# Quarter-size weight casts, a split output projection, scan operands as first states and three smaller moves in a Mamba and mixture-of-experts kernel

## The edit

It has five parts.

- **Casts.** Each of the 32 casts of an expert matrix (2 MB of bf16) becomes four of 512 KB. One is issued at nearly every step from 9 on, where one matrix was issued at every fourth.
- **Output projection.** `op` of 16 matmuls becomes the tasks `opa` and `op` of 8 each. Each waits for its own half of the weights, and the two count 8 and 8 where the plan cuts a step's tasks in two.
- **First states.** In quarters 1 to 3 the first of the two states in a scan starts from the kept state `h_last` as the scan's initial operand, and its decay at position 0 is now computed. Only the second still gets its start through a one-column matmul into PSUM. The decay at position 0 for that is computed for eight groups at a time, no longer for each group.
- **Carry.** The last three columns of the quarter before enter the convolution by three narrow matmuls with the late taps. They were copied ahead of the new columns.
- **Second norm.** Of the first three quarters the sums of two row blocks are combined on GpSimd, and ScalarE computes the reciprocal root for two blocks at once. The shift by the mean leaves `x2`; it is kept in `nm` and added by the last norm's bias.

```diff
+
+
+CAST_STEPS = [n for n in range(9, 256) if not 60 <= n < 66 and not 124 <= n < 130][:128]
...
+                p.put(p.pe, n, "opa", q - 1, i // 4, i % 4)
                 p.put(p.pe, n, "op", q - 1, i // 4, i % 4)
                 p.put(p.act, n + 1, "ev_op", q - 1, i // 4, i % 4)
...
-                p.put(p.act, n, "norm2", q - 1, tb)
+                if tb % 2 == 0:
+                    p.put(p.pool, n - 1, "var", q - 1, tb)
+                    p.put(p.act, n, "norm2", q - 1, tb)
+                    p.put(p.pool, n + 1, "nm", q - 1, tb)
...
+            if q >= 1:
+                for h in range(2):
+                    n = o - 3 + 5 * h
+                    if h == 0:
+                        p.put(p.dve, n - 1, "dt0", q)
+                        p.put(p.act, n, "dt0", q)
+                    p.put(p.dve, n, "a0", q, h)
+                    p.put(p.act, n + 1, "a0", q, h)
+                    p.put(p.dve, n + 2 - (h == 0), "x0", q, h)
...
-COST = {"op": 16, "xproj": 16, "xin": 8, "zin": 8, "w1": 8, "w2": 8, "comb": 10, "conv": 4}
+COST = {"opa": 8, "op": 8, "xproj": 16, "xin": 8, "zin": 8, "w1": 8, "w2": 8, "comb": 10, "conv": 4}
...
-        a0 = sb("a0", (128, 2, NS))
-        dt0 = sb("dt0", (128, 1))
-        x0 = sb("x0", (128, 2, NS), F16)
+        dt0 = sb("dt0", (128, NG))
+        x0 = sb("x0", (128, NG, NS), F16)
...
+            def var(q, tb):
+
+                mv = mv2[:, tb:tb + 2, :]
+                g.wait_ge(a_fev, od.f[("op", q, 1, tb + 1)] + 1)
+                link(g.tensor_add(mv[:, :, 0:2], mv[:, :, 4:8:2], mv[:, :, 5:8:2]))
+                link(g.tensor_scalar(mv[:, :, 2], mv[:, :, 0], -1.0 / D, None, AL.mult))
+                link(g.tensor_mul(mv[:, :, 0], mv[:, :, 2], mv[:, :, 2]))
+                g.tensor_sub(mv[:, :, 1], mv[:, :, 1], mv[:, :, 0]).then_inc(g_var, 1)
+
+            def keep_nm(q, tb):
+
+                mv = mv2[:, tb:tb + 2, :]
+                g.wait_ge(a_n2, 2 * q + tb // 2 + 1)
+                g.tensor_mul(nm[:, 4 * q + tb:4 * q + tb + 2], mv[:, :, 2], mv[:, :, 3]).then_inc(g_nm, 1)
...
-                if step % 4 == 1 and 8 < step and step not in (61, 65, 77, 81) and n_cast < 32:
-                    e, wi = (15 + n_cast // 2) % 16, n_cast % 2
+                if step in CAST_STEPS and n_cast < 128:
+                    e, wi, a, c = (15 + n_cast // 8) % 16, n_cast // 4 % 2, n_cast // 2 % 2, n_cast % 2
                     src = (s_w1, s_w2)[wi] if e == 15 else (e_w1, e_w2)[wi][e]
                     g.wait_ge(v_hc, step)
-                    g.dma_start(scr_e[e, wi], src).then_inc(d_ce[n_cast >= 2], 16)
+                    g.dma_start(scr_e[e, wi, a][:, 2048 * c:2048 * (c + 1)], src[a][:, 2048 * c:2048 * (c + 1)]
+                                ).then_inc(d_ce[n_cast >= 8], 16)
                     n_cast += 1
...
-                if q >= 1:
-                    v.wait_ge(v_hcp, 64 * (q - 1) + 4 * g + 4)
-                    v.tensor_mul(x0[:, s_ % 2, :], a0[:, s_ % 2, :], h_last[:, g, :])
                 v.tensor_mul(wdt[:, s_ % 2, :], dtv[:, s_ % 2, :], xr[:, xs(q, g), :]).then_inc(v_wdt, 1)
 
+            def dt0_in(q):
+
+                v.wait_ge(d_dtr, 16 * (q + 1))
+                v.scalar_tensor_tensor(dt0[:], k_dtw, dtr[:, 0:1], k_dtb, AL.mult, AL.add).then_inc(v_dt0, 1)
+
+            def a0_in(q, h):
+
+                v.wait_ge(a_dt0, 3 * q - 2 + h)
+                v.tensor_mul(rkc[:, 0:128].rearrange("p (g n) -> p g n", n=NS), k_a[:, 8 * h:8 * h + 8, :],
+                             dt0[:, 8 * h:8 * h + 8].unsqueeze(2).broadcast_to((128, 8, NS))).then_inc(v_dt0, 1)
+
+            def x0_mul(q, h):
+
+                v.wait_ge(a_dt0, 3 * q - 1 + h)
+                v.wait_ge(v_hcp, 64 * (q - 1) + 32 * h + 32)
+                v.tensor_mul(x0[:, 8 * h:8 * h + 8, :], x0[:, 8 * h:8 * h + 8, :], h_last[:, 8 * h:8 * h + 8, :]
+                             ).then_inc(v_x0, 1)
+
...
                 k, e = n // 2, n % 2
+                g, at = k // 4 % 16, 4 * (k % 4) + 2 * e
+                first = h_last[:, g, at:at + 1] if k >= 64 else 0.0
                 if k >= 3 and e == 0:
                     v.wait_ge(p_y, k - 2)
                 v.tensor_tensor_scan(hv[:, k % 3, 2 * e:2 * e + 2].rearrange("p n t -> p (n t)"),
                                      av[:, k % 2, 2 * e:2 * e + 2].rearrange("p n t -> p (n t)"),
-                                     XB[e][:].rearrange("p n t -> p (n t)"), 0.0,
+                                     XB[e][:].rearrange("p n t -> p (n t)"), first,
                                      AL.mult, AL.add).then_inc(v_scan, 1)
...
-                mv = mv2[:, tb, :]
+
                 if q == NQ - 1:
+                    mv = mv2[:, tb, :]
                     s.wait_ge(v_s2, tb + 1)
-                    rstd(mv)
-                    wait_xt(x_n)
-                    s.activation(xt[:, x_n % 2, :], xt[:, x_n % 2, :], ACT.Identity, bias=mv[:, 2:3]).then_inc(a_n2, 1)
+                    chain(s.activation(mv[:, 3:4], mv[:, 1:2], ACT.Ln, bias=EPS))
+                    chain(s.activation(mv[:, 3:4], mv[:, 3:4], ACT.Exp, scale=-0.5))
+                    s.activation(nm[:, 4 * q + tb:4 * q + tb + 1], mv[:, 3:4], ACT.Identity, scale=mv[:, 2:3]).then_inc(a_n2, 1)
-                chain(s.activation(mv[:, 0:1], mv[:, 4:5], ACT.Identity, scale=-1.0 / D))
-                chain(s.activation(mv[:, 2:3], mv[:, 5:6], ACT.Identity, scale=-1.0 / D, bias=mv[:, 0:1]))
-                chain(s.activation(mv[:, 0:1], mv[:, 2:3], ACT.Square))
-                chain(s.activation(mv[:, 0:1], mv[:, 0:1], ACT.Identity, scale=-1.0, bias=mv[:, 6:7]))
-                chain(s.activation(mv[:, 1:2], mv[:, 0:1], ACT.Identity, bias=mv[:, 7:8]))
-                rstd(mv)
-                wait_xt(x_n)
-                s.activation(xt[:, x_n % 2, :], xt[:, x_n % 2, :], ACT.Identity, bias=mv[:, 2:3]).then_inc(a_n2, 1)
+                s.wait_ge(g_var, 2 * q + tb // 2 + 1)
+                mv = mv2[:, tb:tb + 2, :]
+                chain(s.activation(mv[:, :, 3], mv[:, :, 1], ACT.Ln, bias=EPS))
+                s.activation(mv[:, :, 3], mv[:, :, 3], ACT.Exp, scale=-0.5).then_inc(a_n2, 1)
...
+                chain(s.activation(mv[:, 3:4], mv[:, 1:2], ACT.Ln, bias=EPS))
+                chain(s.activation(mv[:, 3:4], mv[:, 3:4], ACT.Exp, scale=-0.5))
+                if n < 12:
+                    s.wait_ge(g_nm, n // 2 + 1)
+                chain(s.activation(mv[:, 2:3], mv[:, 3:4], ACT.Identity, scale=mv[:, 2:3], bias=nm[:, n:n + 1]))
...
-                if q == 0 and g == 0:
-                    s.wait_ge(k_dia, 1)
-                chain(s.copy(upre[:, n % 2, 0:3], carry[:, g, 0:3]))
                 wait_f(("xin", q, g))
-                s.copy(carry[:, g, 0:3], fbk(("xin", q, g))[:, T - 3:T])
-                s.copy(upre[:, n % 2, 3:T + 3], fbk(("xin", q, g))[:]).then_inc(a_fev, 1)
+                s.copy(carry[:, (q + 1) % 2, g, 0:3], fbk(("xin", q, g))[:, T - 3:T])
+                s.copy(upre[:, n % 2, 0:T], fbk(("xin", q, g))[:]).then_inc(a_fev, 1)
...
+                if 1 <= q < NQ - 1 and half == 0 and tb % 2 == 0:
+                    s.wait_ge(g_nm, 2 * q - 1 + tb // 2)
...
                 chain(s.activation(dte[:], dtr[:], ACT.Exp, scale=k_dtw[:, g:g + 1], bias=k_dtb[:, g:g + 1]))
-                if q >= 1:
-                    chain(s.activation(dt0[:], dte[:, 0:1], ACT.Ln, bias=1.0))
-                    s.activation(a0[:, s_ % 2, :], k_a[:, g, :], ACT.Exp, scale=dt0[:, 0:1])
                 s.activation(dtv[:, s_ % 2, :], dte[:], ACT.Ln, bias=1.0).then_inc(a_dt, 1)
+
+            def dt0_ln(q):
+
+                s.wait_ge(v_dt0, 3 * q - 2)
+                chain(s.activation(dt0[:], dt0[:], ACT.Exp))
+                s.activation(dt0[:], dt0[:], ACT.Ln, bias=1.0).then_inc(a_dt0, 1)
+
+            def a0_exp(q, h):
+
+                s.wait_ge(v_dt0, 3 * q - 1 + h)
+                s.activation(x0[:, 8 * h:8 * h + 8, :].rearrange("p g n -> p (g n)"), rkc[:, 0:128], ACT.Exp
+                             ).then_inc(a_dt0, 1)
...
-                    inst = s.activation(av[:, k % 2, m, 1:T], dtv[:, s_ % 2, 1:T], ACT.Exp,
+                    c = int(s_ < 16 or m % 2)
+                    inst = s.activation(av[:, k % 2, m, c:T], dtv[:, s_ % 2, c:T], ACT.Exp,
                                         scale=k_a[:, s_ % 16, 4 * j + m:4 * j + m + 1])
                 inst.then_inc(a_a, 1)
...
-                for k in range(4):
-                    inst = t.matmul(ps[:], w[:, k * 128:(k + 1) * 128], upre[:, n % 2, k:k + T],
-                                    start=(k == 0), stop=(k == 3))
+                for k in (3, 2, 1, 0):
+                    tap, late = w[:, k * 128:(k + 1) * 128], 3 - k
+                    if late and q >= 1:
+                        t.matmul(ps[:, 0:late], tap, carry[:, q % 2, g, k:3], start=False, stop=False)
```

(95 more changed lines are left out.)

2 lines of the change are left out of this document (removed).

## The program it belongs to

```python
x = x + _layernorm(_L0_attn_ref(_layernorm(x, axis=-1), ...), axis=-1)
x = x + _layernorm(_L0_ffn_ref(_layernorm(x, axis=-1), ...), axis=-1)

# _L0_attn_ref: d_inner 2048, 16 states for each inner feature
xz = jnp.einsum('bld,de->ble', x, in_proj_w)
x_, z = jnp.split(xz, 2, axis=-1)
xc = lax.conv_general_dilated(xc, conv_w, ..., padding=[(d_conv - 1, 0)], feature_group_count=d_inner)  # 4 taps
x_ = jax.nn.silu(jnp.transpose(xc + conv_b[None, :, None], (0, 2, 1)))
bcd = jnp.einsum('ble,ep->blp', x_, x_proj_w)
Bm, C, dt = bcd[..., :16], bcd[..., 16:32], jax.nn.softplus(bcd[..., -1:] * dt_w + dt_b)
dA = jnp.exp(dt[..., None] * -jnp.exp(A_log))
dBx = (dt * x_)[..., None] * Bm[:, :, None, :]
h = dA_t * h + dBx_t                      # over the 2048 positions
y_t = jnp.einsum('bdn,bn->bd', h, C_t)
y = (y + x_ * D) * jax.nn.silu(z)
return jnp.einsum('ble,ed->bld', y, out_proj_w)

# _L0_ffn_ref: a shared expert and the best 3 of 15 experts
shared = jax.nn.relu(xt @ sW1 + sb1) @ sW2 + sb2
h = jax.nn.relu(jnp.einsum('nd,edh->neh', xt, eW1) + eb1)
ye = jnp.einsum('neh,ehd->ned', h, eW2) + eb2
return shared + jnp.einsum('ned,ne->nd', ye, cw)
```

## Baseline

| quantity | before |
|---|---|
| time, median of 3 runs | 2421.34 us (2400.58 to 2474.61) |
| the profiled execution: span of its slowest core | 2422.7 us |
| spans of the 8 cores | 2398.2 to 2422.7 us |
| TensorE busy, weight loads | 1796.0 us (74%), 1041.7 us |
| VectorE busy | 1643.3 us (68%) |
| ScalarE busy | 1559.6 us (64%) |
| GpSimd busy | 295.3 us (12%) |
| scans on the traced core | start of the first near 105 us, of the last at 1858.2 us |

### Profiler output for the unedited kernel

The page is one execution under the profiler, slowest core; times in us unless marked ns, Lnnn a source line. Parts: engine busy times, 40 slices in busy tenths (PEclk is TensorE's granted clock), DMA queues, the critical chain, the costliest instruction groups (busy, mean ns, idle before and its releaser), DMA issues.

```text
span 2422.7 us, 40627 instructions; the slowest of 8 cores (2398.2 to 2422.7 us)
## 1 busy us (share of the span) xinstructions
PE 1796.0 (74%) x12872; PEld 1041.7 (43%) x12872; DVE 1643.3 (68%) x1605; ACT 1559.6 (64%) x2832; POOL 295.3 (12%) x339
## 2 busy tenths in 40 slices
PE   3774666677777576777687878589899667489995
PEld 1332333333444233334444544365566245166661
DVE  1496899999788699985987998688999310300003
ACT  5765767666986676577868876877886333244442
POOL 0000000020002001100020140014222021022220
PEclk9877798789879787788898988789999889799997
DMA  9589686536564676666331441436555457799966
GB/s 200 160 124 157 98 136 119 103 98 169 160 123 77 107 139 120 146 137 165 85 101 60 157 157 63 149 110 154 196 193 212 153 162 228 270 300 306 301 233 217
DMA packets 80862, 384.22 MB, mean 159 GB/s; under 512 B 21101, under 2 KB 29933, under 8 KB 52872
## 3 DMA queue, kind: packets, MB, share of 16 engines
q0 software_dynamic: 24576, 171.14, 33.7%
q1 hardware_dynamic: 56072, 210.40, 27.6%
HBM read 412.03 MB, written 123.64 MB: 221 GB/s over the span
## 4 chain that ended last, share of the span: by engine, by line
PE 35%; DVE 20%; issue 17%; DMA 13%; ACT 12%; POOL 1%; DVEq 1%; ACTq 0%; SPq 0%; another core or an unknown queue 0%; POOLq 0%
DVE ahv L1209 13%; PE ps_r L1668 6%; PE ps_b L1781 5%; DMA scr_y<-ysc,sinfo 5%; PE ps_y L1797 4%; PE ps_b L1840 3%; ACT ahv L1525 3%; PE ps_r L1706 3%; PE ps_r L1840 3%; PE ps_b L1825 3%; DVE ahv L1225 3%; PE ps_r L1825 2%; DMA wr<-scr_out 2%; PE ps_r L1682 2%; DMA dg<-scr_dg 2%
## 5 line engine op out<-in xcount | busy, mean ns | idle before, releaser
L1209 DVE TENSOR_TENSOR_SCAN ahv<-ahv,ps_b 128x1024 f16<-128x1024 f16 x512 | 1158.8, 2279 | 208.3 <-PE ps_b L1781 182.5
L1525 ACT ACTIVATE ahv<-ds,kc 128x511 f16<-128x511 f16 x1024 | 678.5, 713 | 305.4 <-DVE ahv L1209 298.0
L1781 PE MATMUL ps_b<-bcrep,wbt 128*128 128x128 f16 x4096 | 359.6, 232 | 221.8 <-DVE ahv L1209 213.0
L1781 PEld LDWEIGHTS ps_b<-bcrep,wbt 128*128 128x128 f16 x4096 | 282.2, 104 | 309.8 <-issue 285.5
L1797 PE MATMUL ps_y<-ahv,km 128*128 128x512 f16 x1024 | 314.5, 437 | 59.3 <-DVE ahv L1225 54.6
L1225 DVE TENSOR_TENSOR ahv<-ahv,bcrep 128x2048 f16<-128x2048 f16 x256 | 311.9, 1219 | 0.0
L1668 PE MATMUL ps_r<-xlnT,wr 128*128 128x512 bf16 x896 | 244.9, 423 | 67.1 <-ACT zr L1400 20.5
L1086 DVE BATCH_NORM_STATS2 bst<-ps_r 128x6 f32<-128x512 f32 x6 | 4.2, 698 | 370.8 <-PE ps_r L1854 370.7
L1668 PEld LDWEIGHTS ps_r<-xlnT,wr 128*128 128x128 bf16 x896 | 92.8, 107 | 190.6 <-issue 114.1
L1797 PEld LDWEIGHTS ps_y<-ahv,km 128*128 128x128 f16 x1024 | 92.8, 104 | 175.8 <-issue 127.1
L1840 PE MATMUL ps_r<-wa,hT 128*128 128x512 bf16 x544 | 139.9, 404 | 14.9 <-ACT hT L1484 13.8
(11 more groups left out here) (231 smaller groups left out, 2398.0 us busy)
## 6 DMA issues: line engine op xcount, KB each, us to landing
scr_e<-e_w POOLq DMA_DIRECT2D x30, 2048.0 KB, 15.8
wa<-scr_e POOLq DMA_DIRECT2D x56, 1024.0 KB, 6.9
wr<-scr_in SPq DMA_DIRECT2D x24, 1024.0 KB, 7.5
wa<-scr_e SPq DMA_DIRECT2D x24, 1024.0 KB, 14.0
bcrep<-scr_e SPq DMA_DIRECT2D x20, 1024.0 KB, 26.5
xt<-x SPq DMA_DIRECT2D x30, 512.0 KB, 5.6
wr<-scr_out SPq DMA_DIRECT2D x14, 1024.0 KB, 7.2
bcrep<-scr_bc SPq DMA_DIRECT2D x16, 512.0 KB, 5.3
```

The source lines that it names most:

```text
L1209: v.tensor_tensor_scan(hv[:, k % 3, 2 * e:2 * e + 2].rearrange("p n t -> p (n t)"), av[:, k % 2, 2 * e:2 * e + 2].rearrange("p n t -> p (n ...
L1525: inst = s.activation(av[:, k % 2, m, 1:T], dtv[:, s_ % 2, 1:T], ACT.Exp, scale=k_a[:, s_ % 16, 4 * j + m:4 * j + m + 1])
L1781: inst = t.matmul(XB[e][:, m, b * 128:(b + 1) * 128], wbt[:, s_ % 2, b * 128:(b + 1) * 128], dia[:, at, b * 128:(b + 1) * 128], start=True ...
```

## On the chip

The edit saved 1.4% of the run time.

The kernel after took 2381.32 us (median of 4 runs) where the kernel before took 2419.86 in the same runs. The ratio is 0.9857, with a 95% interval of 0.9817 to 0.9896: 1.4% faster, and inside the forecast's range.

What follows compares the result with a forecast made beforehand. VectorE's scans were taken to set the scan stage's pace, so only its waits and its own work could be won. 18 - 4 + 5 + 12 + 5 = 36 us off 2421 gave 2385 us, range 2335 to 2430.

Steps and rivals of the forecast that it cites:

- ScalarE's lighter work is off the path: Scan stage: ScalarE's lighter work, such as 14.8 us of small exponentials, wins nothing; scans wait for ScalarE only 7.8 us.
- the 182.5 us that the forecast booked as scans' waits for TensorE: Scan stage: VectorE's 51 waits for scan inputs that TensorE builds, out of 208.3 us idle ahead of the scans.
- TensorE's one-column matmuls, put at 18 us: Quarters 1 to 3: TensorE loses 384 of 768 matmuls, 66 us; counted only in 51 waits, about 18 us gained.
- 5 us net on VectorE: Scan stage: VectorE loses 48 products, 8.4 us, and gets 15 small operations, some 3 us; 5 us net gained.
- Shorter casts and the split wait, put at 12 us: TensorE's waits for output and convolution weights, 12.4 and 17.9 us: shorter casts and split wait win back about 12 us.
- the even cut, at 5: Projection cut between a step's two halves: evens TensorE's lead but leaves its sum; given 5 us.
- The way to end slower, pieces that delay the quarters' weights: Cast pieces keep DMA queues full at weight fetches; waits of 12.4 and 17.9 us nearly triple, time 2480 us.
- The carry by matmuls, put at 25 us on TensorE: 144 narrow carry matmuls of 173 ns, mostly in steps where VectorE is last; 4 us taken off the gain.

## Review

### Why the time came out as forecast, for another reason

The forecast was 2385 us and the time 2381, but the sum reached that figure by terms that did not hold; that they came out so near was luck. The main cause of the gain is a part that the forecast had put off the path: the second norm no longer shifts the rows of x on ScalarE. With that norm back on ScalarE and all else as after, the kernel took 2426.4 us, 1.0081 of the time before in the same runs, and the scan stage ended 43.6 us later on the mean of 8 cores; the whole change had ended it 39.0 us earlier. With the casts whole in both kernels, the norm on ScalarE cost 21.6 us. It is the largest part either way. Taken one after the other, the 39.0 us are 6.2 for the split projection, the first states and the carry together, 21.6 for the norm and 11.2 for the smaller casts; if the casts are made smaller first, they cost 10.8 us and the norm brings 43.6. The 6.2 us lie within the spread of the cores, and the time with norm and casts both put back was 0.9996 of that before, so those three parts show no gain of their own.

TensorE's waits in the scan stage for ScalarE's evictions of `zr`, which empty the PSUM banks that TensorE wants next (total us, times, longest), in the kernel before (core 3, 100 to 1860 us) and in the kernel after (core 4, 90 to 1840 us):

```profile
PE ps_r L1668 <- ACT zr L1400: 20.5, 6, 5.4
PE ps_r L1715 <- ACT zr L1400: 6.9, 2, 3.5
```

```profile
PE ps_r L1754 <- ACT zr L1470: 9.1, 4, 3.3
```

- **The step that failed: "ScalarE's lighter work is off the path", because scans waited for ScalarE only 7.8 us.** That row gives the last link alone. ScalarE took its work in order; behind a shift that waited for a late row stood the evictions that free TensorE's banks. In the kernel with the norm back on ScalarE, one late row made ScalarE wait 19.6 us, TensorE 19.8 us for ScalarE, and the scans 19.9 us for TensorE. As means of the 8 cores TensorE waited for these evictions 24.3 us before, 8.9 after, and 57.7 with the norm back on ScalarE. So part of the 182.5 us that the forecast booked as scans' waits for TensorE was ScalarE's; how much of it was not worked out. The Trainium skill, in "Perfetto Trace Analysis", section "Optimization Strategy", says to look at the gaps on the engine that should be saturated and find what its semaphores wait for; this trace agrees, if the search goes on through all three engines.
- **Which part of the norm it is.** With only the small operations of the variance back on ScalarE, and the shift still left to the last norm's bias, the scan stage ended 0.5 us later than after: GpSimd's part is worth nothing that shows. ScalarE had room for them: in the stretch of quarter 2 that holds projection and norm it worked 94.9 us of 120.2. The other 43 us are the shift (12 of 1.15 us), its wait for the rows, and what queues behind both. The shift alone, with the variances on GpSimd, was not tried. But with whole casts ScalarE waited 4.0 us for the rows in place of some 40, and the norm on ScalarE cost 21.6 us in place of 43.6. So the waiting makes about half of the cost; that is an estimate, as the casts change other things too.
- **TensorE's one-column matmuls, put at 18 us, and 5 us net on VectorE.** The 384 matmuls of 173 ns did go. But a scan that starts from an operand took 2336 ns and not 2278, which is 22 us over 384 scans, and the forecast had no such term. With all scans from 0.0 again the scan stage ended 0.3 us later, and the time was 0.9852 of that before where the kernel after has 0.9857: no gain shows. The early decays also brought a wait of VectorE for ScalarE's exponentials, 12.1 us in three pieces.
- **Shorter casts and the split wait, put at 12 us, and the even cut, at 5.** With the matrices cast whole again the scan stage ended 11.2 us later, and with the projection as one task 7.9 us later, which is hardly clear of the spread. The sum is of the forecast's size, but only in part by the waits that the forecast named. As means of the 8 cores, TensorE's wait for output weights fell from 15.7 us to 2.7 and that for convolution weights from 21.7 to 16.1 (on the profiled cores from 12.4 to 2.8 and from 17.9 to 17.8). Most of the 11.2 us arose at another place: with whole casts, twelve products of GpSimd ran in a row behind a cast, and a product of VectorE took 9.4 us meanwhile, where it took at most 0.8 with quarter casts. And the casts' share hangs on the norm: with the norm on ScalarE, quarter casts cost 10.8 us.
- **The way to end slower, pieces that delay the quarters' weights.** The two waits that the forecast named did not grow. TensorE's wait for the input projection's weights did, from 11.6 to 20.7 us as means of the 8 cores, and a like delay met the rows of x: where the norm was on ScalarE, ScalarE waited 34.9 to 45.6 us for them with quarter casts, against 1.7 to 6.6 with whole casts. The change moves that wait to VectorE's addition, where it is 17.3 to 23.4 us.
- **The carry by matmuls, put at 25 us on TensorE.** 144 matmuls of 179 ns took 25.8 us. The 4 us that the forecast took off for them stay open: no kernel without them was tried.

### What to carry to other kernels

A wait in a profile names only the last link; before an engine is called off the path, follow its queue: what stands in order behind the instruction that waits for a transfer, and who waits for that. A row-wide operation that can be folded into a later bias is worth removing above all from an engine that also empties PSUM. And parts of a change are not worth fixed amounts: here the same smaller casts cost 10.8 us or gained 11.2, with the norm on ScalarE or off it.

### What the runs showed of the hardware

The start operand of a scan cost 58 ns (2336 against 2278 ns, 128 x 1024); with all scans from 0.0 again, all took 2279. A cast of a quarter of the size was not near a quarter of the time to landing: 11.1 us for 512 KB, 15.8 for 2048 KB, medians beside the other transfers of the two kernels.

In the kernel before, a copy of 128 x 4 elements on VectorE, 144 ns in the median, once took 11.03 to 11.05 us on each of the 8 cores. GpSimd ran twelve products at that time, and the copy ended as they did. The timelines of GpSimd and of VectorE, core 3:

```profile
960.36 12.09 POOL L995 TENSOR_TENSOR bcrep<-km,bts 128x512 f16<-128x512 f16 x12
```

```profile
961.44 11.04 DVE L1217 COPY h_last<-ahv 128x4 f16<-128x4 f16 x1
```

The Trainium skill, "SBUF — State Buffer", section "SBUF: two separate sides", says that VectorE (in some of its operations) and GpSimd hold a shared pair of ports for a whole instruction, while the other is blocked. The trace agrees that one held up the other, but not for one instruction alone: the copy lasted through eleven of GpSimd's products, of 1.04 us each. In the kernel after, the products came four at a time, and no copy took over 2.9 us.
